# A fused graph and expert layer: the first tile's products moved from eight to twelve tiles behind x, with other places for five transposes

## The edit

The products of the first tile run twelve iterations behind x and no longer eight. The four chunks of the first tile are transposed at iterations 9, 13, 17 and 21 (before: 6, 12, 20, 28). The identity is added to the second tile, and its first two chunks are transposed, at iterations 26 and 30 of the opening; before, VectorE did so in the first step of the loop over tiles, which now leaves them out.

```diff
-LAG = 8
-TURNS = (6, 12, 20, 28)
+LAG = 12
+TURNS = {9: (0, 0), 13: (0, 1), 17: (0, 2), 21: (0, 3), 26: (1, 0), 30: (1, 1)}
...
             if n in TURNS:
-                if n == TURNS[0]:
-                    add_own(0, 0)
-                transpose_chunk(0, 0, TURNS.index(n))
+                if TURNS[n][1] == 0:
+                    add_own(0, TURNS[n][0])
+                transpose_chunk(0, *TURNS[n])
...
             def turn(j):
                 k2, c2 = chunk(k, j, TURN)
+                if (k2, c2) in TURNS.values() and isinstance(i, int) and i == 0:
+                    return
                 if is_(tile(i, k2), lambda t2: 1 <= t2 < T):
```

## What the kernel has to compute

```python
deg = max((adj != 0).sum(-1), 1)
x = x + relu((dinv * (adj + I) * dinv @ layernorm(x) + layernorm(x)) @ W + b)   # dinv = deg ** -0.5
xf = layernorm(x)
probs = softmax(xf @ Wr + br); the two largest, normalised to sum 1, are the weights
y = sum over the two experts e of weight_e * (gelu(xf @ W1[e] + b1[e]) @ W2[e] + b2[e])
x = x + xf + y
```

## Baseline

| what | us |
|---|---|
| time, median of 3 runs (lowest to highest) | 624.11 (623.41 to 626.64) |
| the profiled execution's own time | 624.49 |
| its span | 623.0 |
| TensorE busy in the span | 582.5 (94%) |
| VectorE busy in the span | 460.7 (74%) |
| TensorE busy from 15 to 20 us | 3.62 of 5 |
| TensorE busy from 50 to 55 us | 3.74 of 5 |
| one opening iteration of TensorE without products (x transposes begin at 14.11 and 15.20) | 1.09 |
| one with products (x transposes begin at 21.89 and 23.19) | 1.30 |

### One profiled run, no edit

One profiled execution on the slowest core, in us unless ns is written; L12 is line 12 of the kernel. 1 busy time (PEld: TensorE's weight loads), 2 busy tenths in 40 slices (PEclk: granted clock), 3 DMA queues, 4 the chain that ended last, 5 costly groups with the idle time before them and its releaser, 6 DMA issues. The chain is left out here.

```text
span 623.0 us, 16840 instructions
## 1 busy us (share of the span) xinstructions
PE 582.5 (94%) x4756; PEld 462.4 (74%) x4756; DVE 460.7 (74%) x1469; ACT 236.9 (38%) x483; POOL 309.6 (50%) x361
## 2 busy tenths in 40 slices
PE   8899999999999999999748998999999999999992
PEld 7787888888888888888715665766667777777771
DVE  5776999999999999999755666666666656666561
ACT  3563334434444443433323444444433333333330
POOL 6343466666666666663342334534334444434443
PEclk9999999999999999999959999999999999999997
DMA  9978899999999999998548445766645443444420
GB/s 225 239 122 186 155 203 214 211 214 207 215 201 216 213 211 214 205 199 242 191 141 297 108 112 103 177 139 148 112 71 87 74 87 70 75 77 75 72 45 1
DMA packets 67605, 95.87 MB, mean 154 GB/s; under 512 B 9312, under 2 KB 42112, under 8 KB 67040
## 3 DMA queue, kind: packets, MB, share of 16 engines
q0 software_dynamic: 33408, 52.42, 48.9%
q1 hardware_dynamic: 32672, 40.88, 22.4%
q10 hardware_dynamic: 1472, 1.88, 0.9%
HBM read 103.71 MB, written 26.94 MB: 210 GB/s over the span
## 5 line engine op out<-in xcount | busy, mean ns | idle before, releaser
L505 PE MATMUL bank<-wall,at_xg 128*128 128x257 f16 x1024 | 238.7, 274 | 3.4 <-DVE at_xg L887 3.0
L507 PE MATMUL bank<-wall,at_xg 128*128 128x256 f16 x1024 | 233.4, 273 | 0.0
L1373 POOL DMA_INDIRECT out_dram<-orows,at_xg x79 | 123.5, 1563 | 162.1 <-DMA out_dram<-orows,at_xg 107.2
L1197 DVE SCALAR_TENSOR_TENSOR hl<-bank,xseT 128x512 f16<-128x512 f32 x79 | 54.6, 692 | 92.1 <-ACT xseT L820 92.1
L814 ACT ACTIVATE hgs<-hgs 128x512 f32<-128x512 f32 x79 | 49.8, 630 | 186.9 <-DVE hgs L1191 184.2
L631 PE MATMUL bank<-wall,feat 128*128 (+1 forms) x474 | 116.5, 383 | 2.5 <-DVE feat L1178 2.5
L505 PEld LDWEIGHTS bank<-wall,at_xg 128*128 128x128 f16 x1024 | 102.8, 100 | 20.1 <-DVE at_xg L887 6.8
L1341 POOL DMA_INDIRECT rows<-feat,posi x64 | 73.4, 1147 | 86.9 <-issue 82.2
L507 PEld LDWEIGHTS bank<-wall,at_xg 128*128 128x128 f16 x1024 | 100.2, 98 | 15.0
L657 PE MATMUL bank<-wall,xseT 128*128 (+1 forms) x632 | 108.3, 273 | 0.0
L887 DVE STREAM_TRANSPOSE at_xg<-abuf 128x512 int32<-128x512 int32 x128 | 87.0, 698 | 4.0 <-DVE abuf L879 0.3
(11 more groups left out here) (151 smaller groups left out, 768.1 us busy)
## 6 DMA issues: line engine op xcount, KB each, us to landing
abuf<-in_adj_dram POOLq DMA_DIRECT2D x128, 256.0 KB, 6.5
wst<-in_L_ffn_W_dram SPq DMA_DIRECT2D x32, 512.0 KB, 8.0
at_xg<-rows SPq DMA_DIRECT2D x79, 136.0 KB, 2.2
out_dram<-orows SPq DMA_DIRECT2D x32, 128.0 KB
abuf<-in_L_ffn_b_dram SPq DMA_DIRECT2D x4, 1024.0 KB, 8.0
wall<-in_x_dram SPq DMA_DIRECT2D x10, 256.0 KB, 11.7
rows<-pad POOLq DMA_DIRECT2D x11, 136.0 KB, 5.5
out_dram<-orows,at_xg POOLq DMA_INDIRECT x79, 3.8
```

The lines of the kernel that those rows point to most:

```text
L505: both = [lambda: pe.matmul(ps_acc[odd][:, 0:D + 1], w, yh[:, j, 0:D + 1], start=j == 0, stop=j == T - 1), lambda: pe.matmul(ps_acc[odd][: ...
L507: lambda: pe.matmul(ps_acc[odd][:, 0:D], w, yl[:, j, :], start=False, stop=False)]
L1197: V.scalar_tensor_tensor(out=hl[:, r % 2, :], in0=q_g[r % 2][:, :], scalar=SH, in1=hh[:, r % 2, :], op0=ALU.mult, op1=ALU.subtract).then_i ...
L1373: L.indirect_dma_start(out, bass.IndirectOffsetOnAxis(ap=info[r][:, 0:1].bitcast(U32), axis=0), orow[r], None, bounds_check=N - 1, oob_is_ ...
```

## Expected

TensorE was taken to bound the stretch changed, waiting 3.0 us for late transposed chunks. The sum was 624.1 - 1.7 (first wait) - 1.3 (second) + 0.3 (wait left) = 621.4 us, range 620.2 to 623.3.

## Measured

The kernel needs nearly the same time, 0.44% less.

The changed kernel took 622.90 us (median of 19 runs, 621.85 to 624.79), the kernel before 625.41 us over as many runs. The two medians are 2.51 us apart. The ratio worked out over all the runs is 0.9956, 95% interval 0.9946 to 0.9966: 2.75 us faster, between 2.1 and 3.4 us (0.0044, 0.0034 and 0.0054 times 625.41). The profiled span fell from 623.0 to 620.6 us.

The account below looks back on a forecast made before the run.

Parts of the forecast that it names:

- the two waits are all there is to win: TensorE, first 110 us: only two chunk waits, 3.0 us together (0.48%); gaining over 0.5% needs something beyond them.
- the gain is carried through: After 55 us TensorE waits for no chunk, so time won in the opening should last to the end.
- the first wait falls from 1.72 to 0.3 us: Ahead of tile 0's first product: TensorE arrives near 23.0, the chunk near 22.9 to 23.3, leaving 0.3 us of wait.
- the second wait of 1.26 us goes: Ahead of tile 1's first product: its two chunks are ready long before TensorE ends tile 0 near 52; 1.3 us won.
- the four product pairs more in the tail: End of tile 0: four more products run alone in the tail, but are the same products, so no work is added.
- The degree: VectorE, behind tile 0: starts about 3 us earlier than 55.45, so the chunks behind it keep their lead.
- transposes on iterations with a variance might cost the gain: Iterations 9, 13, 17, 21: VectorE's bursts hold back y some 0.9 us each, giving back 3.6 us and more: 625 us.

## Looking back

### Why the prediction was right, and which term of it was mis-sized

The main cause: TensorE, which bounds the opening and the graph stage (from 54 to 300 us it was busy for 244.6 us of 246), waited 3.0 us for adjacency chunks that VectorE transposed late, and waits 1.0 us for them after the change. Of the 3.0 us, 1.72 stood ahead of the first product of the first tile (tile 0) and 1.26 ahead of the first product of the second (tile 1). Tile 1 starts 2.00 us sooner, the expert table 1.98 us sooner, and the kernel was measured 2.75 us faster (2.1 to 3.4). The forecast was 2.7 us, 621.4 us where the kernel before took 624.1 us. That 2.7 lies so near 2.75 is in part luck: the waits shrank by 2.0 us, 0.7 us less than forecast. The rest of the measured gain has no row of its own, and when the same kernel was measured once more the gain was 2.4 us (1.2 to 3.7).

**That the two waits are all there is to win.** It held. TensorE's other waits in the opening and the graph stage are the ones of before. One of them, the start-up wait for ScalarE, was 1.05 us before and 1.69 us after, but it ends at 12.06 to 12.18 us in every profile, whatever its length.

**That the gain is carried through.** It held: the changed kernel is ahead by 2.00 us at tile 1, by 1.98 us at the end of the graph stage and by 2.02 us at the last expert block.

**That the first wait falls from 1.72 to 0.3 us.** This is the term that was mis-sized: 0.99 us was left. TensorE reached the place near 23 us, as forecast, but the chunk came at 24.05 and not at 22.9 to 23.3. The forecast counted on VectorE catching up once its own wait of 1.44 us was gone. With TensorE free of the wait, VectorE instead follows it at some 1.09 us an iteration, still waiting 0.2 to 0.3 us for ScalarE's high part of y, and began iteration 9 only at 21.49. That iteration holds 2.56 us of work up to the end of the transpose: low part, statistics, variance, identity, transpose. With nothing changed but the first chunk's transpose moved to iteration 8, ahead of the variance, it starts at 21.44 and not at 23.34, the wait is gone, and tile 1 starts 1.06 us sooner than in the changed kernel (rows of one execution of each).

**That the second wait of 1.26 us goes.** It went. But the forecast gave it to the transposes' new places alone and took the four product pairs more in the tail for neutral. They are neutral in TensorE's work, and still take 0.89 us of the wait. With the lag of twelve and tile 0's four transposes moved, but tile 1's left in the loop, the work on x and VectorE's transposes behind it came 1.40 us sooner, TensorE only 0.51 us sooner, and the wait fell to 0.37 us. With only tile 1's two chunks moved into the opening, and the lag of eight kept, it fell to nothing, and 0.17 us came back at the third chunk. The four product pairs follow each other at 0.22 us, 0.11 us a matmul. The Trainium skill, "TensorE: Matmul & The Clock Gate", section "Back-to-back issue gap", gives N / 2.4 + 2.5 ns for an isolated matmul of N columns at full clock, which makes an estimate of 109 ns for 256 columns. The trace agrees, though each matmul here has new weights loaded for it. The degree, which VectorE was to start about 3 us sooner, started 2.25 us sooner (53.20 and not 55.45), held by TensorE's products; TensorE waited for none of the chunks behind it.

**That transposes on iterations with a variance might cost the gain.** This was the way to a slower kernel, at 625 us. It did not happen. VectorE's bursts were as long as feared (27.44 to 29.56 us at iteration 13, 2.1 us), but those at 13, 17 and 21 stopped TensorE nowhere; only the one at 9 cost anything, as the first chunk's own delay.

**Why it stayed within half a per cent.** The ceiling of 3.0 us, 0.48%, decided that before any detail. The medians of the kernel before were 624.1 us in the first three runs and 625.4 us over 19, a difference of 1.3 us against a gain of 2 to 3, so the ratio is the number to read. The two spans differ by 2.4 us and not 2.0: 0.4 us is the landing of a scatter at the very end, which differs from one execution to another. The expert stage alone varied by 1.5 us (290.94 and 292.43 us) without any difference in its code.

### What to carry to other kernels

When a bounding engine waits for a helper that does several jobs in program order, removing the helper's waits does not make it early: it follows the pace of what feeds it, so add up its jobs of the very iteration and put the one that is awaited ahead of the ones that aren't. Two changes that shorten the same wait don't add up: here the lag with the first tile's transposes won 1.39 us at the end of the graph stage, the second tile's transposes 1.08 us, and both together 1.98 us. So run the halves, and read each at a marker instruction soon behind the change. A microsecond in 600 was seen at such markers here, and hardly in the times.

### What the runs showed of the hardware that was not expected

After a short stretch without work TensorE's clock can be at the lower level, and need not be. With the first chunk transposed at iteration 8, one execution began to multiply x by W at 7.36 us (the kernel before: 8.57 us), and then had nothing to do for 2.35 us. It came back at 12.15 us with a granted clock of 0.50, the lower of its two levels (1.2 and 2.4 GHz), until past 15 us. The short matmul ahead of the first adjacency product (L557) came at 24.55 us; it came at 22.98 us in another execution of the same kernel, where the idle time was 1.65 us and the clock stayed at 1.00: 1.57 us lost. The five other profiles had idle times of 1.05 to 1.69 us there and no fall.

The length of the idle time alone does not decide it. Ahead of a small matmul near 309 us (L489, near the end of the graph stage) TensorE was idle for 2.40 us in all seven profiles. It came back with a granted clock of 1.00 in five of them and of 0.50 in two. One of the two is the kernel with the lag of twelve and tile 1's transposes left in the loop, whose clock had stayed at 1.00 from 8 to 53 us. What decides it, and how often it comes, is open; executions of one kernel that differ by a microsecond or two may differ in this.
